# ScalarE's copies and evictions ahead of the latent exponentials, and VectorE's context rotation and statistics in pieces, in a two-layer decoder

## The chip, the cores and the metric

The kernel runs on one core of one Trainium2 chip. Five engines work side by side, each through its own queue in program order: TensorE (PE, matrix products and transpositions into eight PSUM banks), VectorE (DVE), ScalarE (ACT), GpSimd (POOL) and SyncE (SP, which issues the DMAs). They wait for one another by semaphores alone. The metric is the device time of one launch in microseconds.

## The reference

Two decoder layers, each with a self-attention, a second attention and a feed-forward part, and a layer norm over x plus the part's output behind each. The batch has 4 sequences of 256 tokens, width 256. The change lies in the second layer's two attentions:

```python
# causal attention (16 heads of 16), rotary embedding on q and k
scores = einsum('bhqd,bhkd->bhqk', q, k) / sqrt(HD)
attn = softmax(where(causal, -inf, scores))
x = layernorm(x + (attn @ v) @ Wo.T)
# latent attention: 16 heads, keys and values from a context of width 64
kv_rope = kv_c * cos + rotate_half(kv_c) * sin
q_r = q_big @ W_qr ; k_r = kv_rope @ W_kr
attn = softmax(q_r @ k_r.T)                     # (4, 16, 256, 256)
out = ((attn @ kv_rope) @ w_kc_kv.T) @ Wo.T
x = layernorm(x + out)
```

Before it stand a linear attention, a two-layer graph attention and a gated feed-forward with ternary weights; behind it a mixture of 8 experts with the two best.

## The kernel before

Everything is written by hand: each engine's program is a list of Python loops, and semaphores tie the engines together. There is no scheduler, so the order of the lines is the order of the instructions on that engine. All activations stay in SBUF, with 128 tokens to a tile (`T`, eight tiles) and 512 tokens to a half (`p`).

The causal attention (`stage_d` of each engine) works in steps k = 0 to 36; a step is a pair of heads of one sequence, 8 steps (`DP`) to a sequence. In step k TensorE computes the scores of pair k + 1 into two of three banks, turns two tiles of rotated heads, turns the probabilities of pair k - 2 (`turn`, ahead of which `keep_busy` multiplies ones by ones), and in odd steps mixes values (`mix`). VectorE takes the row minimum of the negated, masked scores of pair k (L1630), the reciprocal of the sums of pair k - 1 (L1644), and moves one turned head of pair k - 3 (L1650). ScalarE moves the other turned head (the eviction with the semaphore `d_eva`), then computes the exponentials of pair k (L1187). GpSimd divides by the sums (L1929). A score bank comes free when VectorE has taken its minimum, so TensorE's scores of pair k + 1, in step k, wait for the first minimum of VectorE's step k.

Other work is put into certain steps: at the end of VectorE's step 12 the rotation of the context (`context_rope`, eight instructions); in step 24 the statistics of the first half's rows for the layer norm behind this attention (`statistics(3, 0)`: four of L1324, four of L1327); in step 25 the scaling of these rows (`norm_scale`, L1351). The scaling waits for GpSimd's inverse root (`inverse_std`, L1857 and L1858), which stands in GpSimd's program between the divisions of steps 23 and 24. From step 24 on the queries of the latent attention are computed. TensorE multiplies them (L806); ScalarE copies the rounded part (`latent_queries`); VectorE subtracts it for the remainder (`query_rest`, L1585), and with that the bank is free for TensorE's next query.

The latent attention (`stage_e`) has 32 steps of a pair of heads, and its first steps overlap the last of the causal attention: TensorE's and VectorE's step k = 32 ends with latent step 0, ScalarE's step k = 33 holds latent step 0, and k = 34 latent step 1. In a latent step TensorE computes scores (L822) and the next query (L806), VectorE takes row maxima (L1682), ScalarE computes four exponentials (L1206) and then copies the query.

Of the kernel before, what the change touches and what calls it, by code (L numbers as in the profile page):

```python
# [31 lines left out]
ALU = mybir.AluOpType  # L32
# [4 lines left out]
B, S, D = 4, 256, 256  # L37
NPAIR = 2
TILES = B * S // P
# [18 lines left out]
DP = AH // 2  # L58
# [26 lines left out]
def build_decoder(nc, x, x_t, ctx_rows, ctx_t, wa, gat_w0, gat_w1, gat_a, gat_b, ffn1, ffn3, ffn2,  # L85
# [3 lines left out]
    with ctx:  # L89
# [38 lines left out]
        mrope = sb("mrope", [P, 2, 2, CTX])  # L128
# [854 lines left out]
        def _(act):  # L983
            def copy(dst, src, scale=1.0):
                return act.activation(dst, src, ACT.Copy, scale=scale)  # L985
# [161 lines left out]
            def stage_d():  # L1147
# [7 lines left out]
                for k in range(DP * B + 3):  # L1155
                    b, i = k // DP, k % DP
                    T = 2 * b + 2
                    if k >= DP * B:
                        latent_step(k - DP * B - 1)
                    if k == 3 * DP + 2:  # L1160
                        turn_context()
                    if k == 3 * DP + 4:
# [12 lines left out]
                    if n >= 0:  # L1175
                        act.wait_ge(d_pt, n + 1)
                        if n >= 8:
                            act.wait_ge(d_av, (n - 8) // 4 + 1)
                        copy(ptd[:, n % 8, :], bank[3 + n % 2][:, 0:384]).then_inc(d_eva, 1)
                    if k < DP * B:  # L1180
                        for n in (2 * k, 2 * k + 1):
                            act.wait_ge(d_max, n + 1)
                            if n >= 6:
                                act.wait_ge(d_pt, n - 5)
                            for s in range(2):
                                o, w = (0, P) if s == 0 else (P, 2 * P)
                                last = act.activation(pd[:, n % 6, o:o + w], ns_d[:, n % 3, o:o + w], ACT.Exp,  # L1187
                                                      bias=nmin_d[:, n % 6, s:s + 1], scale=-1.0,
                                                      accum_out=sum_d[:, n % 6, s:s + 1])
                            last.then_inc(d_exp, 1)  # L1190
# [88 lines left out]
            latent_step = stage_e()  # L1279
# [15 lines left out]
        def _(dve):  # L1295
            links = [0]

            def link(ins):

                links[0] += 1  # L1300
                ins.then_inc(dve_link, 1)
                dve.wait_ge(dve_link, links[0])
# [212 lines left out]
                if part == 2:  # L1515
                    last.then_inc(quant, 1)

            def context_rope():
                dve.wait_ge(ld["ctxr"], 16)
                dve.wait_ge(ld["mrope"], 16)  # L1520
                kv, hf = KVR[:, :, 0, :], CTX // 2
                dve.wait_ge(y_ready, 3 * TILES)
                for s in range(2):
                    dve.tensor_tensor(kv_cos[:, s::2, :], kv[:, s::2, :],
                                      mrope[:, 0, s, :].unsqueeze(1).broadcast_to([P, B, CTX]), ALU.mult)
                    for a in range(2):
                        last = dve.tensor_tensor(kv_sin[:, s::2, a * hf:(a + 1) * hf], kv[:, s::2, (1 - a) * hf:(2 - a) * hf],
                                                 mrope[:, 1, s, a * hf:(a + 1) * hf].unsqueeze(1).broadcast_to([P, B, hf]),
                                                 ALU.mult)
                link(last)  # L1530
                for a in range(2):
                    last = dve.tensor_tensor(KVR[:, :, a, :], kv_cos[:, :, :], kv_sin[:, :, :], ALU.add)
                last.then_inc(kvr_done, 1)

            def x_rest(p, banks=(6, 7)):

# [74 lines left out]
            def stage_d():  # L1611
# [7 lines left out]
                for k in range(DP * B + 5):  # L1619
# [38 lines left out]
                    if T < TILES:  # L1658
                        if i == 0:
                            rotate(*((T, 7) if b else (T + 1, 4)))  # L1660
                        if i == 1 and b:
                            rotate(T + 1, 6)
                    if k == DP + 4:
                        context_rope()
                    if k == 3 * DP:
                        statistics(3, 0)
                    if k == 3 * DP + 1:
                        norm_scale(3, 0)
                    if k >= DP * B:
# [406 lines left out]
```

## Time and profile before

| | |
|---|---|
| three runs | 658.74, 662.65, 663.8 us; median 662.65 |
| profiled execution, its own time | 661.11 us, of which the span is 659.3 us |
| busy share of the span | PE 93%, DVE 71%, ACT 59%, POOL 43% |
| causal attention | from about 245 us to 357 us, its last steps under the first latent ones |
| latent attention | from 355.7 us to about 509 us |
| mean granted TensorE clock | 0.979 of full speed |

A span is the time from the first instruction's start to the last one's end. Matmuls are pipelined and the ends shown for them are modelled, so two that follow each other overlap a little in the rows. Behind an instruction that had to wait, brackets give the engine's idle time before it and the engine and line that ended the wait.

### The profile page before, as it was taken

How to read it: one execution, taken by the hardware profiler on the slowest of the kernel's cores; microseconds unless marked ns; L12 is line 12 of the kernel's file. 1: busy time of each engine (PE TensorE's matmuls, PEld its weight loads, DVE VectorE, ACT ScalarE, POOL GpSimd, SP SyncE). 2: the span in 40 equal slices, each digit the busy share in tenths (PEclk: the TensorE clock that was granted, in tenths of full speed). 3: DMA queues.
4: the chain of work that ended last, by engine and by line, in shares of the span. 5: the costliest groups of instructions: out<-in, count | busy, mean ns of one | idle time of the engine just before them, and what ended most of it. 6: DMA issues, size and time to landing. Idle time of an engine off the chain costs nothing.

```text
span 659.3 us, 13678 instructions
## 1 busy us (share of the span) xinstructions
PE 612.7 (93%) x4556; PEld 488.1 (74%) x4556; DVE 469.4 (71%) x1476; ACT 386.7 (59%) x1160; POOL 284.2 (43%) x484
## 2 busy tenths in 40 slices
PE   9988879999979999989997889999999999999994
PEld 5676557878757667666676778887877888888883
DVE  2688998777967856868784687788686765555556
ACT  2487688979943548776875545655555654333221
POOL 2536676757722005544944744343463224222002
PEclk9999789999999999999999999999999999999997
DMA  8700004511040040000000000000001111000001
GB/s 246 255 1 2 1 1 94 166 32 66 1 161 1 0 177 16 2 2 2 1 2 1 1 2 2 1 1 1 2 1 50 48 49 49 2 0 1 1 1 64
DMA packets 7690, 24.84 MB, mean 38 GB/s; under 512 B 2141, under 2 KB 3101, under 8 KB 7005
## 3 DMA queue, kind: packets, MB, share of 16 engines
q1 hardware_dynamic: 7621, 23.97, 11.2%
q8 instruction: 37, 0.61, 0.4%
q14 instruction: 32, 0.26, 0.1%
HBM read 22.92 MB, written 1.05 MB: 36 GB/s over the span
## 4 chain that ended last, share of the span: by engine, by line
PE 69%; DVE 16%; ACT 7%; issue 6%; POOL 1%; DVEq 0%; POOLq 0%; ACTq 0%
PE bank L921 13%; PE bank L365 11%; PE bank L934 6%; PE bank L846 4%; PE bank L806 4%; PE bank L713 3%; PE bank L822 3%; PE bank L862 3%; DVE A L1454 3%; PE bank L362 2%; PE bank L406 2%; ACT A L1068 2%; ACT A L1206 2%; DVE A L1463 2%; PE bank L590 2%
## 5 line engine op out<-in xcount | busy, mean ns | idle before, releaser
L365 PE MATMUL bank<-ident,A 128*128 128x128 f32 x800 | 117.2, 280 | 14.4 <-POOL A L1906 8.3
L365 PEld LDWEIGHTS bank<-ident,A 128*128 128x128 f32 x800 | 91.5, 144 | 32.2 <-POOL A L1906 15.6
L1906 POOL TENSOR_SCALAR A<-A 128x256 f32<-128x256 f32 x128 | 83.2, 661 | 46.4 <-DVE A L1445 45.3
L1929 POOL TENSOR_SCALAR A<-A 128x256 f32<-128x256 f32 x128 | 59.3, 483 | 76.0 <-DVE A L1676 76.0
L1206 ACT ACTIVATE A<-bank,A 128x256 f32<-128x256 f32 x128 | 59.0, 473 | 56.1 <-DVE A L1682 56.1
L1929 POOL TENSOR_SCALAR A<-A,sum_d 128x128 f32<-128x128 f32 (+1 forms) x128 | 52.8, 434 | 54.4 <-DVE sum_d L1644 54.1
L921 PE MATMUL bank<-RF 128*128 128x512 f32 x288 | 67.7, 390 | 0.0
L1068 ACT ACTIVATE A<-A 128x256 f32<-128x256 f32 x128 | 63.5, 501 | 0.0
L921 PEld LDWEIGHTS bank<-RF 128*128 128x128 f32 x288 | 53.3, 188 | 10.6
L1258 ACT ACTIVATE A<-bank 128x512 f32<-128x512 f32 x32 | 19.0, 598 | 69.8 <-PE bank L921 69.8
L1187 ACT ACTIVATE A<-A,nmin_d 128x128 f32<-128x128 f32 (+1 forms) x128 | 56.4, 446 | 5.6 <-DVE nmin_d L1630 5.6
L1770 DVE TENSOR_TENSOR A<-A,bank 128x512 f32<-128x512 f32 x32 | 21.9, 687 | 53.0 <-ACT A L1258 28.0
L1056 ACT ACTIVATE A<-bank 128x512 f32<-128x512 f32 x64 | 37.8, 593 | 21.8 <-PE bank L514 18.8
L1454 DVE CUSTOM_DVE_ANT_0 A<-A 128x256 f32<-128x256 f32 x128 | 49.0, 419 | 0.0
L1682 DVE TENSOR_REDUCE A<-bank 128x2 f32<-128x512 f32 x64 | 42.6, 672 | 8.1 <-PE bank L822 8.0
L1630 DVE CUSTOM_DVE_ANT_0 A<-bank,tri 128x128 f32<-128x128 f32 (+1 forms) x128 | 38.6, 353 | 10.5 <-PE bank L713 9.1
L1937 POOL TENSOR_TENSOR RF<-MW,RF 128x1536 fp32r<-128x1536 f32 (+1 forms) x8 | 21.4, 2670 | 52.4 <-ACT RF L985 52.4
L1463 DVE COPY A<-bank 128x512 f32<-128x512 f32 x64 | 43.7, 684 | 0.1
L1857 POOL TENSOR_SCALAR veps<-mean_var 128x4 f32<-128x4 f32 (+1 forms) x13 | 4.1, 312 | 91.7 <-DVE mean_var L1327 61.8
L1689 DVE COPY A<-bank 128x512 f32<-128x512 f32 x64 | 41.0, 681 | 2.3 <-PE bank L365 2.3
L985 ACT ACTIVATE A<-bank 128x512 f32<-128x512 f32 (+3 forms) x58 | 25.9, 475 | 27.1 <-PE bank L406 17.3
L513 PE MATMUL bank<-R,RA 104*128 104x256 f32 x128 | 39.6, 331 | 0.2 <-ACT A L1056 0.2
(185 smaller groups left out, 1511.4 us busy)
## 6 DMA issues: line engine op xcount, KB each, us to landing
MW<-moe_dram SPq DMA_DIRECT2D x8, 768.0 KB, 4.3
MW<-ffn_dram SPq DMA_DIRECT2D x3, 768.0 KB, 16.4
MW<-m_q_dram SPq DMA_DIRECT2D x2, 1024.0 KB, 7.1
MW<-m_o_dram SPq DMA_DIRECT2D x1, 2048.0 KB, 9.7
MW<-m_kcq_dram SPq DMA_DIRECT2D x2, 768.0 KB, 6.6
XT<-x_t_dram SPq DMA_DIRECT2D x2, 512.0 KB, 5.3
X<-x_dram SPq DMA_DIRECT2D x1, 1024.0 KB, 13.6
WEa<-c_sel_dram SPq DMA_DIRECT2D x1, 832.0 KB
```

Of the source, the lines that this page charges most:

```text
L365: return pe.transpose(dst, src, ident[:])
L513: pe.matmul(to, sel_r[:, h, :], rows[:, j * S:(j + 1) * S], start=True, stop=False)
L921: last = pe.matmul(ps[:], w_[:, part, c, mc * P:(mc + 1) * P], x_[:, c, :], start=(i == 0), stop=(i == 5))
L1068: last = act.activation(pb[:, n % 4, s * S:(s + 1) * S], eb[:, n % 2, s * S:(s + 1) * S], ACT.Exp, bias=nmax_b[:, n % 4, s:s + 1], scale=-1.0,
L1187: last = act.activation(pd[:, n % 6, o:o + w], ns_d[:, n % 3, o:o + w], ACT.Exp, bias=nmin_d[:, n % 6, s:s + 1], scale=-1.0, accum_out=sum ...
L1206: last = act.activation(pe_[:, n % 6, s * S:(s + 1) * S], bank[n % 3][:, s * S:(s + 1) * S], ACT.Exp, bias=nmax_e[:, n % 6, s:s + 1], accu ...
L1454: last = dve.tensor_tensor_reduce(eb[:, n % 2, s * S:(s + 1) * S], nl[:, n % 2, s * S:(s + 1) * S], mask[lp % 2][:, 2 * j + s, :], 1.0, BI ...
L1463: dve.tensor_copy(ptb[n // 4 % 2][:, n % 4, :], bank[2 + n % 2][:]).then_inc(b_ev, 1)
L1682: dve.tensor_reduce(nmax_e[:, n % 6, :], bank[n % 3][:].rearrange("p (s n) -> p s n", s=2), AX.X, ALU.max, negate=True).then_inc(e_max, 1)
L1689: dve.tensor_copy((pte1 if n // 4 % 2 else pte0)[:, n % 4, :], bank[3 + n % 2][:]).then_inc(e_ev, 1)
L1906: last = pool.tensor_scalar(w, w, sum_b[:, n % 4, s:s + 1], 1.0, ALU.mult, ALU.mult)
L1929: last = pool.tensor_scalar(w, w, sums[:, n % ring, s:s + 1], 1.0, ALU.mult, ALU.mult)
```

## The change

It has three parts. In ScalarE's `stage_d`, the latent step (exponentials and its query copy) is called behind the query copies and the eviction of the same step, and not ahead of them. In VectorE's `stage_d`, the context rotation is cut into four pieces, at the end of steps 12, 13, 14 and 15. And the statistics of the first half's rows are taken as two halves of two tiles, in steps 20 and 24.

```diff
--- before.py
+++ after.py
@@ -1155,8 +1155,6 @@
                 for k in range(DP * B + 3):
                     b, i = k // DP, k % DP
                     T = 2 * b + 2
-                    if k >= DP * B:
-                        latent_step(k - DP * B - 1)
                     if k == 3 * DP + 2:
                         turn_context()
                     if k == 3 * DP + 4:
@@ -1177,6 +1175,8 @@
                         if n >= 8:
                             act.wait_ge(d_av, (n - 8) // 4 + 1)
                         copy(ptd[:, n % 8, :], bank[3 + n % 2][:, 0:384]).then_inc(d_eva, 1)
+                    if k >= DP * B:
+                        latent_step(k - DP * B - 1)
                     if k < DP * B:
                         for n in (2 * k, 2 * k + 1):
                             act.wait_ge(d_max, n + 1)
@@ -1515,22 +1515,27 @@
                 if part == 2:
                     last.then_inc(quant, 1)
 
-            def context_rope():
-                dve.wait_ge(ld["ctxr"], 16)
-                dve.wait_ge(ld["mrope"], 16)
+            def context_rope(piece):
                 kv, hf = KVR[:, :, 0, :], CTX // 2
-                dve.wait_ge(y_ready, 3 * TILES)
-                for s in range(2):
+                if piece == 0:
+                    dve.wait_ge(ld["ctxr"], 16)
+                    dve.wait_ge(ld["mrope"], 16)
+                    dve.wait_ge(y_ready, 3 * TILES)
+                if piece < 2:
+                    s = piece
                     dve.tensor_tensor(kv_cos[:, s::2, :], kv[:, s::2, :],
                                       mrope[:, 0, s, :].unsqueeze(1).broadcast_to([P, B, CTX]), ALU.mult)
                     for a in range(2):
-                        last = dve.tensor_tensor(kv_sin[:, s::2, a * hf:(a + 1) * hf], kv[:, s::2, (1 - a) * hf:(2 - a) * hf],
+                        last = dve.tensor_tensor(kv_sin[:, s::2, a * hf:(a + 1) * hf],
+                                                 kv[:, s::2, (1 - a) * hf:(2 - a) * hf],
                                                  mrope[:, 1, s, a * hf:(a + 1) * hf].unsqueeze(1).broadcast_to([P, B, hf]),
                                                  ALU.mult)
-                link(last)
-                for a in range(2):
-                    last = dve.tensor_tensor(KVR[:, :, a, :], kv_cos[:, :, :], kv_sin[:, :, :], ALU.add)
-                last.then_inc(kvr_done, 1)
+                    if piece == 1:
+                        link(last)
+                    return
+                last = dve.tensor_tensor(KVR[:, :, piece - 2, :], kv_cos[:, :, :], kv_sin[:, :, :], ALU.add)
+                if piece == 3:
+                    last.then_inc(kvr_done, 1)
 
             def x_rest(p, banks=(6, 7)):
 
@@ -1660,10 +1665,10 @@
                             rotate(*((T, 7) if b else (T + 1, 4)))
                         if i == 1 and b:
                             rotate(T + 1, 6)
-                    if k == DP + 4:
-                        context_rope()
-                    if k == 3 * DP:
-                        statistics(3, 0)
+                    if DP + 4 <= k < DP + 8:
+                        context_rope(k - DP - 4)
+                    if k in (2 * DP + 4, 3 * DP):
+                        row_statistics(3, 0, k // (3 * DP))
                     if k == 3 * DP + 1:
                         norm_scale(3, 0)
                     if k >= DP * B:
```

The first place is ScalarE's queue at the passage from the causal to the latent attention (steps 33 and 34). L1206 are the latent exponentials, `R<-bank` the query copies, `E<-bank` the evictions of turned probabilities.

```order
 L985 ACTIVATE R<-bank 128x256 x2
 L985 ACTIVATE E<-bank 128x384
-L1206 ACTIVATE A<-bank,A 128x256 x4
 L985 ACTIVATE R<-bank 128x256 x2
 L985 ACTIVATE E<-bank 128x384
 L1206 ACTIVATE A<-bank,A 128x256 x4
-L985 ACTIVATE R<-bank 128x256
-L985 ACTIVATE E<-bank 128x384
+L985 ACTIVATE E<-bank 128x384
+L1206 ACTIVATE A<-bank,A 128x256 x4
+L985 ACTIVATE R<-bank 128x256
 L1206 ACTIVATE A<-bank,A 128x256 x4
 L985 ACTIVATE R<-bank 128x256
```

The two query copies and the eviction of step 33 now stand ahead of latent step 0's four exponentials, and the eviction of step 34 ahead of latent step 1's; the single query copy of latent step 1 still follows its own exponentials.

The second place is VectorE's queue from the end of step 12. First as it was (L1656 moves the mixed values, L1630 is the next step's first minimum):

```order
L1656 COPY E<-bank 128x256
L1524 TENSOR_TENSOR Q<-KVR,mrope 128x4x64
L1527 TENSOR_TENSOR Q<-KVR,mrope 128x4x32 x2
L1524 TENSOR_TENSOR Q<-KVR,mrope 128x4x64
L1527 TENSOR_TENSOR Q<-KVR,mrope 128x4x32 x2
L1532 TENSOR_TENSOR KVR<-Q 128x8x64 x2
L1630 ISA A,nmin_d<-bank,tri 128x128
```

And as it is now, steps 12 and 13:

```order
L1661 COPY E<-bank 128x256
L1526 TENSOR_TENSOR Q<-KVR,mrope 128x4x64
L1529 TENSOR_TENSOR Q<-KVR,mrope 128x4x32 x2
L1635 ISA A,nmin_d<-bank,tri 128x128
...
L1655 COPY E<-bank 128x384
L1526 TENSOR_TENSOR Q<-KVR,mrope 128x4x64
L1529 TENSOR_TENSOR Q<-KVR,mrope 128x4x32 x2
L1635 ISA A,nmin_d<-bank,tri 128x128
```

Between the moved values and the next minimum stand three multiplications where eight instructions stood; the other three multiplications follow in step 13, and one addition each in steps 14 and 15 (the lines from here on are 2 to 5 higher than before).

The third place is VectorE's queue at the end of step 24, as it was:

```order
L1650 COPY E<-bank 128x384
L1656 COPY E<-bank 128x256
L1324 BN_STATS stat<-R 128x6 x4
L1327 BN_AGGR mean_var<-stat 128x2 x4
L1630 ISA A,nmin_d<-bank,tri 128x128
```

And as it is now:

```order
L1655 COPY E<-bank 128x384
L1661 COPY E<-bank 128x256
L1333 BN_STATS stat<-R 128x6 x2
L1336 BN_AGGR mean_var<-stat 128x2 x2
L1635 ISA A,nmin_d<-bank,tri 128x128
```

Two of each instead of four stand ahead of the minimum; the same four rows now also stand at the end of step 20.

## Rows read from the trace of the kernel before

**Rows 1.** The page, section 4: the chain that ended last, by engine.
```profile
PE 69%; DVE 16%; ACT 7%; issue 6%; POOL 1%; DVEq 0%; POOLq 0%; ACTq 0%
```

**Rows 2.** Timeline of TensorE, scores of pairs 14 to 16: start, length (us); last row the chain.
```profile
287.34 0.92 PE L713 MATMUL bank<-A 16*128 16x128 f32 x8 [1.97 <-DVE nmin_d L1630]
290.44 0.92 PE L713 MATMUL bank<-A 16*128 16x128 f32 x8
...
292.83 0.85 PE bank L713 x8
```

**Rows 3.** Timeline of VectorE, steps 12 to 16.
```profile
283.46 0.51 DVE L1524 TENSOR_TENSOR Q<-KVR,mrope 128x256 f32<-128x256 f32 x1
...
284.50 0.41 DVE L1524 TENSOR_TENSOR Q<-KVR,mrope 128x256 f32<-128x256 f32 x1
...
285.35 1.29 DVE L1532 TENSOR_TENSOR KVR<-Q 128x512 f32<-128x512 f32 x2
286.56 0.28 DVE L1630 CUSTOM_DVE_ANT_0 A<-bank,tri 128x128 f32<-128x128 f32 x1
...
288.26 0.29 DVE L1630 CUSTOM_DVE_ANT_0 A<-bank,tri 128x128 f32<-128x128 f32 x1
...
295.72 0.43 DVE L1317 TENSOR_TENSOR R<-bank,X 128x256 f32<-128x256 f32 x1 [2.59 <-PE bank L384]
```

**Rows 4.** Timeline of GpSimd: divisions in step 12 and of step 23, and the root.
```profile
282.52 1.91 POOL L1929 TENSOR_SCALAR A<-A,sum_d 128x128 f32<-128x128 f32 x4 [2.36 <-DVE sum_d L1644]
...
326.21 1.63 POOL L1929 TENSOR_SCALAR A<-A,sum_d 128x128 f32<-128x128 f32 x4
...
328.24 1.04 POOL L1858 TENSOR_TENSOR rstd<-veps,minus_half 128x4 f32<-128x4 f32 x1
```

**Rows 5.** Timeline of TensorE, scores of pairs 26 and 27.
```profile
328.31 0.92 PE L713 MATMUL bank<-A 16*128 16x128 f32 x8 [1.53 <-DVE nmin_d L1630]
...
331.86 0.38 PE L713 MATMUL bank<-A 16*128 16x128 f32 x2
```

**Rows 6.** Timeline of VectorE, end of step 24 to the start of step 26.
```profile
325.83 1.39 DVE L1324 BATCH_NORM_STATS2 stat<-R 128x6 f32<-128x256 f32 x4
...
327.56 0.26 DVE L1630 CUSTOM_DVE_ANT_0 A<-bank,tri 128x128 f32<-128x128 f32 x1
...
329.31 1.61 DVE L1351 TENSOR_SCALAR X<-R,mean_var,rstd 128x256 f32<-128x256 f32 x4
330.84 0.27 DVE L1630 CUSTOM_DVE_ANT_0 A<-bank,tri 128x128 f32<-128x128 f32 x1
```

**Rows 7.** The chain of waits, 355 to 368 us: start, length, what.
```profile
355.80 0.95 PE bank L822 x12
...
359.40 0.28 ACT R L985
...
360.61 0.95 PE bank L806 x6
361.56 1.84 PE bank L362 x10
363.40 1.62 PE bank L822 x8
...
367.67 0.28 ACT R L985
```

**Rows 8.** Timelines of VectorE, ScalarE and TensorE at the same passage.
```profile
356.74 1.29 DVE L1682 TENSOR_REDUCE A<-bank 128x2 f32<-128x512 f32 x2 [2.36 <-PE bank L822]
...
357.47 0.47 ACT L1206 ACTIVATE A<-bank,A 128x256 f32<-128x256 f32 x1 [4.08 <-DVE A L1682]
...
365.34 0.82 PE L365 MATMUL bank<-ident,A 128*128 128x128 f32 x6
...
367.82 0.51 ACT L985 ACTIVATE E<-bank 128x384 f32<-128x384 f32 x1
```

**Rows 9.** Windows there: stretch, length, busy PE, PEld, DVE, ACT, POOL, granted clock.
```profile
362.00:363.00 1.00, 1.00 (x7) 1.00 (x6) 0.00 (x0) 0.00 (x0) 0.04 (x1) 0.50 0.00 0
```

## The prediction

> **What bounds the kernel now.** The chain of waits says that TensorE carries 69% of the span, VectorE 16% and ScalarE 7% [rows 1]. An engine that TensorE does not wait for is therefore worth nothing, and the change touches only VectorE and ScalarE. So I went along TensorE's timeline through the causal attention (its steps k = 0 to 36 run from 245 us to about 380 us) and looked for idle time just where the diff has moved something. There are three places.
>
> At 287.34 TensorE has been idle for 1.97 us before the scores of pair 14, and VectorE ended the wait [rows 2]. At 328.31 it has been idle for 1.53 us, again for VectorE [rows 5]. The largest is the passage from this stage to the latent attention. There the chain leaves TensorE at 356.75, goes through VectorE's row maxima, ScalarE's exponentials and a ScalarE copy at 359.40, and comes back at 360.61 [rows 7]. TensorE does nothing in these 3.9 us. Behind that its clock is granted at 0.50, the 1.2 GHz level, until about 365 us [rows 9].
>
> **The context rotation in four pieces.** All of it now runs at the end of VectorE's step 12, from 283.46 to the next minimum at 286.56 [rows 3]: 3.10 us. TensorE goes on 287.34 - 286.56 = 0.78 us after VectorE begins that minimum. It was ready at 287.34 - 1.97 = 285.37.
> - Step 12 keeps the first three multiplications, and they are through at 284.50. The minimum starts there, TensorE could go on at 285.28, and the stall of 1.97 us is gone.
> - Do the other pieces bring it back? A plain step of VectorE lasts 288.26 - 286.56 = 1.70 us [rows 3], and piece 1 lasts 285.35 - 284.50 = 0.85. So step 14 begins at 284.50 + 1.70 + 0.85 = 287.05 and releases TensorE at 287.83. TensorE needs 290.44 - 287.34 = 3.10 us from one scores to the next [rows 2] and comes at 285.37 + 3.10 = 288.47. The margin is 0.64.
> - Piece 2 is one addition of 1.29 / 2 = 0.65. Step 15 begins at 289.40 and releases TensorE at 290.18. The following distance is 2.4 us (290.44 to 292.83, [rows 2]), so TensorE comes at about 290.85. The margin is again over 0.6.
> - Piece 3 falls into step 15, behind which VectorE waits 2.59 us for TensorE's output projection at 295.72 [rows 3]. It is covered. Without that cover it would cost 0.65.
>
> The term is **1.97 us**. Its bounds are 0 (the pieces stall TensorE as the block did) and 1.97, since nothing else is removed there. I take the upper end, because both margins are three quarters of a piece.
>
> One thing works against it. The first multiplication takes 0.51 us and its twin 0.41 [rows 3], and GpSimd divides beside the first one only. GpSimd's four divisions last 1.91 us there and 1.63 elsewhere [rows 4]. Now pieces 1 and 2 will run beside divisions too, at 0.1 to 0.2 us extra for each, which the margins hold.
>
> The Trainium skill (SBUF — State Buffer, section "SBUF: two separate sides") has a harder rule: a VectorE instruction with two SBUF inputs and a GpSimd instruction that reads SBUF lock each other out for a whole instruction. The row agrees that the two disturb each other, but its 0.10 us is not a whole division. By the rule the term would be about 1.4 us instead of 1.97; that is the third rival.
>
> **The statistics in two halves.** The block of eight instructions lasts from 325.83 to 327.56, 1.73 us [rows 6]. Half of it moves to step 20. The half that stays should take 0.87 plus some 0.05 for its own link, so VectorE's next minimum starts 0.8 us earlier and the 1.53 us stall shrinks to about 0.7. But this is mostly given back one step later. VectorE's scaling of the rows waits for GpSimd's inverse root. GpSimd is busy with divisions until 326.21 + 1.63 = 327.84 and finishes the root at 328.24 + 1.04 = 329.28 [rows 4], and the scaling starts at 329.31 [rows 6]. Earlier statistics don't bring GpSimd there sooner. So the scaling and the minimum at 330.84 stay where they are. That minimum releases TensorE at 330.84 + 0.78 = 331.62, where it now comes at 331.86 [rows 5]. The term is **0.24 us**, bounds 0 and 0.8. The moved half (0.92) lies in step 20. That step has the same work as step 14, whose piece of 0.65 left over 0.6, so I cost it at nothing; without that slack it would be at most 0.9.
>
> **ScalarE's order at the passage.** No instruction is added, no semaphore is new, and no DMA moves. ScalarE now waits 4.08 us before its first latent exponential [rows 8]. The copies of the last two queries (heads 6 and 7 of the first batch) and the eviction of probability 61 wait only for TensorE work that is done before the first latent scores, so all three fit into that wait. The exponentials still start at 357.47, when the row maximum comes.
> - Gain: VectorE's two remainders of these queries need the copies. Now the first copy is over at 359.68 and TensorE starts 0.93 later [rows 7]. In the new order VectorE itself is the last: its two row maxima end at 356.74 + 1.29 = 358.03 [rows 8]. So TensorE starts at about 358.03 + 0.9 = 358.93, **1.68 us** earlier, and idles 2.2 us instead of 3.9.
> - Loss: the eviction of probability 63 now stands ahead of the next pair's exponentials, and it waits for TensorE's turn of that head, which comes behind the second scores. Those scores end at 365.02 [rows 7], the turn at 365.34 + 0.82 = 366.16 [rows 8], 1.14 later. The eviction holds ScalarE some 0.4 more (0.51 long, [rows 8]). The exponentials could have started 0.7 behind the scores, after the row maximum, and now start about 1.55 behind. Queued behind them is the copy at 367.67 [rows 7], for which VectorE and then TensorE wait. So **0.83 us** is lost on the path.
>
> Net **0.85 us**. Bounds: -0.83 if the earlier copies free nothing; +1.68 if the eviction's wait hides; and 1.43 on top if the clock holds (next part).
>
> **Sum.** 1.97 + 0.24 + 0.85 = 3.06 us. Against the profiled execution's own 661.11 us that is 658.05. This execution lies 1.5 us under the median of the three runs shown (662.65) and within their 658.74 to 663.8. I keep its base: **658.0 us**.
>
> **The rivals.**
> - *Forecast, 0.45*: the three terms hold, and the clock still falls once behind the shorter gap. 658.0.
> - *The clock stays at 2.4 GHz, 0.30.* At the low level ten filler matmuls take 1.84 us and the scores 1.62, where the scores before the gap take 0.95 [rows 7]. Scaled alike the fillers need 1.08, so 0.76 + 0.67 = 1.43 us come on top: 656.6. For it: the gap of 1.97 us at 287 is followed by no fall (TensorE's matmuls there are as short as before). Against it: 2.2 is longer than 1.97, and the wait of the exponentials adds a second idle spell shortly behind.
> - *VectorE and GpSimd block each other for whole instructions, 0.10.* Three multiplications of piece 1, each behind one division of 1.63 / 4 = 0.41, cost 1.2 us against a margin of 0.64. TensorE stalls 0.6, so 658.6. The 0.10 us of the one row that shows it speaks against it.
> - *The reorder on ScalarE gives nothing, 0.08.* The wait for the turn takes back what the copies gave, because at the low clock the turn, too, is slow. Then 1.97 + 0.24 remain: 658.9; with the full 0.83 as a loss, 659.7.
> - *Slower, 0.07.* Through the latent steps behind 366 us TensorE waits a little in many steps, and work that arrives earlier meets the clock's falls elsewhere. Each additional fall costs 1.43 us, so from the third on (3 x 1.43 = 4.29 against 3.06) the kernel is slower than before: 662.3. The spread of 5 us among the runs before, with nothing changed, speaks for such a size; that nothing in the change makes these steps wait longer speaks against it.
>
> The range goes from the kept clock and the bounds (1.97 + 0.8 + 1.68 + 1.43 = 5.9, so 655.2; a further us for the spread of the runs) to no net gain: 654.2 to 661.3. A measurement of this kernel tells about 1% (6.6 us) from no change. All cases but the tails lie within it: faster by over 1% 0.10 (the kept clock and one or two falls fewer elsewhere), within 1% 0.87, slower 0.03.
>
> **What would show it.** The scores of pairs 14, 15 and 16 should follow without TensorE idle. The wait at 328 should be about 0.7 us, and VectorE should then wait for the inverse root. At the passage TensorE's gap should be 2.2 us, and the copies should stand ahead of ScalarE's first exponential. The second pair's exponentials should start at the end of an eviction and not of a row maximum. The granted clock behind the gap decides between the first two cases. I am wrong if TensorE stalls before pairs 14 to 16, if its gap at the passage stays near 3.9 us, or if time appears behind 380 us, where no order is changed.

## The result: 1% faster, in the range, by twice the sum

The changed kernel takes 655.12 us (median of four runs, 654.51 to 657.35); the kernel before, beside it, 663.22 us (four runs, 658.74 to 664.32). The ratio is 0.9896, interval [0.9853, 0.994]. Six more runs beside eleven of before gave 653.84 against 661.17 us, ratio 0.9893 [0.986, 0.9926]. The gain is about 7 us. The time lies in the predicted range and the direction is right, but the forecast gain was 3.06 us, and 1.0 to 1.1% lies just beyond what I had called "within 1%".

The profiled execution of the changed kernel took 657.35 us, its span 655.5 with a mean granted clock of 0.984 (before: 659.3 and 0.979). The chain by engine, from its page, answers to [rows 1]:

```profile
PE 67%; DVE 18%; issue 7%; ACT 6%; DMA 1%; POOL 1%; DVEq 0%; POOLq 0%; SPq 0%; ACTq 0%
```

TensorE still carries the span. (Times in the two profiles are each counted from their own start, so the same work stands at somewhat different times in them.) Its timeline at the three places (start, length, idle time before with its releaser) answers to [rows 2, 5, 7]:

```profile
286.67 0.92 PE L713 MATMUL bank<-A 16*128 16x128 f32 x8
289.77 0.92 PE L713 MATMUL bank<-A 16*128 16x128 f32 x8
292.09 0.92 PE L713 MATMUL bank<-A 16*128 16x128 f32 x8
...
326.86 0.92 PE L713 MATMUL bank<-A 16*128 16x128 f32 x8 [0.75 <-DVE nmin_d L1635]
...
359.06 0.36 PE L806 MATMUL bank<-RF,WCr 128*128 128x256 f32 x1 [2.13 <-DVE RD L1590]
359.84 1.28 PE L362 MATMUL bank<-ones 128*128 128x128 f32 x10
...
364.69 0.39 PE L822 MATMUL bank<-RF,RD 64*128 64x256 f32 x2 [0.80 <-ACT A L1206]
```

The scores of pairs 14, 15 and 16 come without idle time, where pair 14 had waited 1.97 us. The second wait is 0.75 instead of 1.53, and the gap of 3.9 us is 2.13. The last row is the new wait of the next pair, for ScalarE's exponentials.

VectorE's timeline answers to [rows 3, 6]:

```profile
285.86 0.28 DVE L1635 CUSTOM_DVE_ANT_0 A<-bank,tri 128x128 f32<-128x128 f32 x1
...
287.50 0.41 DVE L1526 TENSOR_TENSOR Q<-KVR,mrope 128x256 f32<-128x256 f32 x1
287.83 0.68 DVE L1529 TENSOR_TENSOR Q<-KVR,mrope 128x128 f32<-128x128 f32 x2
288.55 0.29 DVE L1635 CUSTOM_DVE_ANT_0 A<-bank,tri 128x128 f32<-128x128 f32 x1
...
295.05 0.76 DVE L1317 TENSOR_TENSOR R<-bank,X 128x256 f32<-128x256 f32 x2 [1.93 <-PE bank L384]
...
328.60 1.60 DVE L1351 TENSOR_SCALAR X<-R,mean_var,rstd 128x256 f32<-128x256 f32 x4 [0.80 <-POOL rstd L1863]
```

The minimum behind piece 0 starts at 285.86, and the scores of pair 14 follow 0.81 us later, at 286.67. Piece 1 of the rotation takes 288.55 - 287.50 = 1.05 us; the last piece is covered, since a wait of 1.93 for TensorE is still there behind it. The scaling now waits 0.80 us for the inverse root. Beside piece 1 GpSimd divides, four divisions in 1.98 us:

```profile
287.23 1.98 POOL L1934 TENSOR_SCALAR A<-A,sum_d 128x128 f32<-128x128 f32 x4 [1.43 <-DVE sum_d L1649]
```

ScalarE's timeline at the passage answers to [rows 8]:

```profile
354.47 0.38 ACT L985 ACTIVATE R<-bank 128x256 fp32r<-128x256 f32 x1 [0.88 <-PE bank L806]
355.18 0.39 ACT L985 ACTIVATE R<-bank 128x256 fp32r<-128x256 f32 x1 [0.32 <-PE bank L806]
356.06 0.49 ACT L985 ACTIVATE E<-bank 128x384 f32<-128x384 f32 x1 [0.49 <-PE bank L365]
357.69 0.47 ACT L1206 ACTIVATE A<-bank,A 128x256 f32<-128x256 f32 x1 [1.14 <-DVE A L1687]
...
363.14 0.49 ACT L985 ACTIVATE E<-bank 128x384 f32<-128x384 f32 x1 [3.52 <-PE bank L365]
363.52 0.47 ACT L1206 ACTIVATE A<-bank,A 128x256 f32<-128x256 f32 x1
365.32 0.40 ACT L985 ACTIVATE R<-bank 128x256 fp32r<-128x256 f32 x1
```

Both copies and an eviction stand ahead of the first exponential, and the second pair's exponentials start at the end of an eviction (the row of 363.14), which had waited 3.52 us for TensorE's turn.

The windows (stretch, length, busy time of PE, PEld, DVE, ACT, POOL, granted clock, DMA share, GB/s) answer to [rows 9]:

```profile
328.00:329.00 1.00, 1.00 (x6) 1.00 (x5) 0.40 (x2) 0.79 (x5) 0.91 (x2) 0.50 0.00 0
360.00:361.00 1.00, 1.00 (x11) 0.93 (x9) 0.00 (x0) 0.00 (x0) 0.47 (x2) 1.00 0.00 0
362.00:363.00 1.00, 1.00 (x10) 0.86 (x8) 0.94 (x3) 0.00 (x0) 0.08 (x1) 1.00 0.00 0
```

Behind the passage the clock is now granted in full, at 2.4 GHz. At 328, behind the shortened second wait, it is at 1.2 GHz, where before had it in full:

```profile
329.00:332.00 3.00, 3.00 (x37) 2.30 (x36) 2.94 (x14) 2.85 (x12) 2.16 (x5) 1.00 0.00 0
```

**Stage by stage.** The four stretches between landmarks of TensorE's timeline are, in us (the second execution is that of `changed_again`, below):

| from, to | before | after | after, second execution |
|---|---|---|---|
| first causal scores (L713), first output projection (L384) | 49.64 | 47.61 | 47.60 |
| that, first latent scores (L822) | 62.11 | 63.00 | 61.80 |
| that, last output projection (L384) | 26.41 | 24.00 | 23.96 |
| that, first expert matmul (L921) | 130.43 | 128.84 | 128.87 |

The first stretch holds the rotation: 2.03 us. The second holds the statistics: 0.31 us where the clock holds, hidden by the fall at 328 in the profiled execution. The third holds ScalarE's order: 2.45 us. The fourth has no changed order; it gained 1.57 because before's clock fell at 460.7 and neither of the others did.

**A measure of the clock.** The low level is half of the high one. So (1 - mean granted clock) x 2 x span is the time that an execution spent at 1.2 GHz; I call it its low time, and one unbroken stretch at the low level a fall. Every run lists span and clock. Over 35 runs of before, low time went from 20 to 33 us, and the span followed it: span = 648.2 + 0.42 x low time, correlation 0.97. A fall of 3.4 us, as behind the passage in before, thus costs about 1.43 us, the price of [rows 7]. By this line a run has a span at zero low time, which is what the order of the work is worth, and the rest is the clock. The other kernels with 12 runs or more have slopes of 0.29 to 0.54, so where low times differ by 8 us, the difference "at zero" is good to about 1 us.

### The profile page after: what moved, and what is told of

The parts are those of the page before. It is cut to its first block, busy times and chain, and to the rows that moved or that the text cites. A ratio compares the mean times of both kernels' runs of the same rounds, so it can differ in the third digit from the quotient of the medians.

```text
span 655.5 us, 13678 instructions
## 1 busy us (share of the span) xinstructions
PE 610.9 (93%) x4556; PEld 488.2 (74%) x4556; DVE 469.1 (72%) x1476; ACT 387.1 (59%) x1160; POOL 284.4 (43%) x484
## 3 DMA queue, kind: packets, MB, share of 16 engines
HBM read 22.92 MB, written 1.05 MB: 37 GB/s over the span
## 4 chain that ended last, share of the span: by engine, by line
PE 67%; DVE 18%; issue 7%; ACT 6%; DMA 1%; POOL 1%; DVEq 0%; POOLq 0%; SPq 0%; ACTq 0%
PE bank L921 13%; PE bank L365 11%; PE bank L934 6%; PE bank L846 4%; PE bank L806 4%; PE bank L713 4%; DVE A L1454 3%; PE bank L822 3%; PE bank L862 3%; DVE A L1463 2%; PE bank L406 2%; DVE X L1351 2%; PE bank L590 2%; PE bank L362 2%; ACT A L1206 2%
## 5 line engine op out<-in xcount | busy, mean ns | idle before, releaser
L365 PEld LDWEIGHTS bank<-ident,A 128*128 128x128 f32 x800 | 91.7, 144 | 32.9 <-POOL A L1911 16.1
L1206 ACT ACTIVATE A<-bank,A 128x256 f32<-128x256 f32 x128 | 59.0, 474 | 48.2 <-DVE A L1687 48.1
L921 PE MATMUL bank<-RF 128*128 128x512 f32 x288 | 67.7, 390 | 0.0
L921 PEld LDWEIGHTS bank<-RF 128*128 128x128 f32 x288 | 53.3, 188 | 10.6
L985 ACT ACTIVATE A<-bank 128x512 f32<-128x512 f32 (+3 forms) x58 | 25.8, 474 | 29.3 <-PE bank L406 19.5
```

The lines of the kernel that those rows point to most:

```text
L365: return pe.transpose(dst, src, ident[:])
L921: last = pe.matmul(ps[:], w_[:, part, c, mc * P:(mc + 1) * P], x_[:, c, :], start=(i == 0), stop=(i == 5))
L1206: last = act.activation(pe_[:, n % 6, s * S:(s + 1) * S], bank[n % 3][:, s * S:(s + 1) * S], ACT.Exp, bias=nmax_e[:, n % 6, s:s + 1], accu ...
```

## The experiments

All means of span and low time are over the runs of one kernel; "at zero" is the mean span less 0.42 x the mean low time. Each ratio is to the runs of before in the nearest row above it, which ran beside it.

| kernel | median us | ratio, interval | low time | at zero |
|---|---|---|---|---|
| before, 35 runs | 660.83 | | 25.3 | 648.2 |
| rope_pieces_only | 658.72 | 0.9971 [0.9951, 0.9992] | 25.8 | 646.2 |
| act_order_only | 657.99 | 0.9966 [0.994, 0.9992] | 23.1 | 647.1 |
| stats_halves_only | 661.45 | 1.0008 [0.9983, 1.0032] | 26.6 | 648.4 |
| fillers_in_gap_old_order | 658.23 | 0.9982 [0.9958, 1.0006] | 20.4 | 648.7 |
| before, 11 other runs, same chip | 661.17 | | 25.3 | 648.9 |
| changed_again | 653.84 | 0.9893 [0.986, 0.9926] | 17.2 | 644.7 |
| changed_fillers_in_gap | 653.32 | 0.9883 [0.9854, 0.9912] | 16.1 | 644.9 |
| changed_eviction_63_behind | 653.79 | 0.9887 [0.9858, 0.9915] | 19.6 | 643.6 |
| changed_scaling_step_26 | 654.47 | 0.9901 [0.9872, 0.9929] | 19.4 | 644.7 |
| before, 26 runs, another chip | 659.43 | | 23.4 | 648.4 |
| fillers_in_three_waits_old_order | 658.09 | 0.9965 [0.9946, 0.9983] | 18.8 | 647.9 |
| changed_without_stats_halves | 656.61 | 0.9956 [0.9934, 0.9978] | 22.3 | 645.6 |
| act_order_and_fillers_pair_14 | 657.63 | 0.9972 [0.9949, 0.9994] | 22.1 | 647.2 |
| best_of_parts | 652.72 | 0.9897 [0.9876, 0.9918] | 17.4 | 643.6 |

### Each part alone

**The rotation's pieces** in the kernel before (the call; `context_rope` itself is as in the change):

```diff
-if k == DP + 4: context_rope()
+if DP + 4 <= k < DP + 8: context_rope(k - DP - 4)
```

> Only the context rotation in four pieces; ScalarE's order and the statistics as before. Theory of the steps: TensorE's idle 1.97 us before the scores of pair 14 is gone and nothing replaces it, so from the first scores to the output projection (28 us later) the trace is 2.0 us shorter than before, and the time falls by 2 us (ratio 0.997) but for the clock's falls. Rival (VectorE and GpSimd block each other for whole instructions): a multiplication beside GpSimd's divisions grows by 0.4 us, TensorE idles 0.6 us before pair 15, and the stretch is only 1.4 us shorter. The passage to the latent attention must look as before: 3.9 us idle and a fall of the clock to 0.50 behind it.

The first stretch is 47.60 us, 2.04 less, as in the changed kernel. At zero low time the span is 2.0 shorter, and the median 2.1. The term of 1.97 holds, and alone it brings no more. The passage has its gap of 3.90 us, as expected, and the clock falls there, this time for 6.8 us. It also falls for 3.4 us behind the wait of 1.53 before pair 26, where before's profiled execution had no fall:

```profile
327.00:329.00 2.00, 2.00 (x12) 1.48 (x15) 1.94 (x11) 0.89 (x2) 1.05 (x4) 0.50 0.00 0
358.00:363.00 5.00, 4.34 (x22) 4.15 (x24) 1.05 (x4) 0.38 (x1) 0.93 (x2) 0.50 0.00 0
```

**ScalarE's order:** `latent_step` behind the eviction, in the kernel before.

```diff
-if k >= DP * B:
-    latent_step(k - DP * B - 1)
 ... (the step's eviction)
+if k >= DP * B:
+    latent_step(k - DP * B - 1)
```

> Only ScalarE's new order at the passage; rotation and statistics as before. Theory of the steps: TensorE's gap falls from 3.9 to about 2.15 us, the second pair's exponentials wait for the eviction of probability 63 (0.8 us lost), net 0.85 us; if the clock stays at 1.00 behind the gap, another 1.4, together 2.3 to 2.4 as in the changed kernel's trace. So a time 0.9 to 2.4 us under before (ratio 0.9965 to 0.9985). Rival (the clock's falls, not the order, made the measured 8 us): the same net, but the clock falls in about as many stretches as before, and the time lies within 1 us of before.

The third stretch is 23.96 us, 2.45 less than before's, and the ratio 0.9966. In this profiled execution the wait before pair 14, which this kernel still has, was followed by a fall. TensorE's row, then the windows:

```profile
287.40 1.55 PE L713 MATMUL bank<-A 16*128 16x128 f32 x8 [1.97 <-DVE nmin_d L1630]
```

```profile
287.00:288.00 1.00, 0.60 (x6) 0.63 (x8) 1.00 (x8) 0.71 (x3) 0.01 (x1) 0.77 0.00 0
288.00:291.00 3.00, 3.00 (x16) 2.35 (x14) 1.63 (x10) 1.75 (x7) 2.31 (x6) 0.50 0.00 0
294.00:297.00 3.00, 3.00 (x15) 2.35 (x13) 1.42 (x10) 0.60 (x1) 0.86 (x3) 0.50 0.02 5
298.00:299.00 1.00, 1.00 (x9) 0.62 (x6) 0.00 (x0) 1.00 (x6) 0.00 (x0) 1.00 0.00 0
```

The clock is low from 287.5 to 297.8, and the first stretch takes 54.40 us instead of 49.64. The same wait of 1.97 us in before's profiled execution had no fall behind it:

```profile
287.00:288.00 1.00, 0.66 (x8) 0.55 (x8) 1.00 (x8) 0.77 (x3) 0.07 (x1) 1.00 0.00 0
```

The same wait in the same place is thus followed by a fall in one execution and not in another (the kernels differ only in ScalarE's order, some 65 us later). A single trace of before had not told me that.

**The halves of the statistics** in the kernel before:

```diff
-if k == 3 * DP: statistics(3, 0)
+if k in (2 * DP + 4, 3 * DP): row_statistics(3, 0, k // (3 * DP))
```

> Only the statistics in two halves; rotation and ScalarE's order as before. Theory of the steps: TensorE's wait before the scores of pair 26 falls from 1.53 to about 0.75 us, VectorE then waits 0.8 us for GpSimd's inverse root, and 0.24 us remain one step later: the time is the same as before (ratio 0.9996). Rival (the earlier statistics free more than the next scores): 0.8 us or more remain at the first latent scores.

TensorE's rows for pairs 26 and 27:

```profile
325.98 0.93 PE L713 MATMUL bank<-A 16*128 16x128 f32 x8 [0.75 <-DVE nmin_d L1630]
...
330.00 0.92 PE L713 MATMUL bank<-A 16*128 16x128 f32 x8 [0.41 <-DVE nmin_d L1630]
```

The wait of 1.53 became 0.75, and 0.41 of it comes back at the next scores: the second stretch is 61.78 us, 0.33 less. The first stretch is 49.65, so the half that was moved to step 20 costs nothing. The time does not move.

**Fillers in the gap of the passage**, old order. They keep TensorE busy while it waits:

```diff
 scores(0)
+keep_busy(15, 2)
 latent_queries(1, 0, 7)
```

> The kernel before with 15 filler products of the ones behind the first latent scores, where TensorE idles 3.9 us; nothing else moves. They add 3.3 us of TensorE work inside the gap. Theory (the clock's fall behind the gap costs 1.43 us): the gap shrinks to about 0.6 us, the clock stays at 1.00 behind it, and the time from the first latent scores to the second falls by 1.3 to 1.5 us, with no change of any order; ratio 0.998. Rival (the low clock is hidden under waits of VectorE and ScalarE): the clock stays at 1.00, but the second pair's exponentials start as late as before, gain under 0.3 us.

TensorE's rows, then a window:

```profile
354.96 3.62 PE L362 MATMUL bank<-ones 128*128 128x128 f32 x30
358.93 0.36 PE L806 MATMUL bank<-RF,WCr 128*128 128x256 f32 x1 [0.35 <-DVE RD L1586]
359.71 1.28 PE L362 MATMUL bank<-ones 128*128 128x128 f32 x10
```

```profile
361.00:364.00 3.00, 2.94 (x38) 2.22 (x40) 1.35 (x3) 1.34 (x6) 1.21 (x3) 1.00 0.00 0
```

With the order unchanged and the gap filled, the clock holds and the third stretch is 25.03 us: 1.38 less, against 1.43 from [rows 7]. So of the 2.43 that it gained in the changed kernel, 1.38 is the clock and 2.43 - 1.38 = 1.05 the order.

**What this leaves open.** The three recorded ratios multiply to 0.9971 x 0.9966 x 1.0008 = 0.9945, about 3.6 us. The changed kernel has 0.989. Alone, the parts have low times of 23 to 27 us; together they have 17 to 20. By the column "at zero" the parts alone give 2.0, 1.1 and -0.2 us and all together 3.5, so most of the missing half lies in the clock.

### The changed kernel with one thing altered

**The same kernel again**, no edit:

> The changed kernel once more, in more rounds, beside the same kernel before. Theory of the steps: the parts measured alone add up, 2.0 us for the rotation, 0.3 for the statistics and 2.4 for ScalarE's order with the clock kept, 4.7 us in all, so a ratio of 0.993 (656 us beside 660.8). Rival (the first measurement of 8 us is what the change is worth, and the parts alone miss an interplay): ratio 0.989 to 0.990, 654 us.

The ratio of 0.9893 is what the rival expected; the theory's 0.993 is outside the interval. Its profiled execution had its only low stretch between the start and the tail at 73.7 us (6.8 long). The wait of 0.75 us, behind which the first execution had its fall, ends at 323.01 here, and the clock stays up behind it:

```profile
324.00:327.00 3.00, 2.62 (x32) 2.02 (x32) 2.25 (x9) 2.28 (x8) 2.59 (x5) 1.00 0.00 0
```

**Fillers in the gap of 2.13 us** as well (`+keep_busy(9, 2)` behind `scores(0)`).

> The changed kernel with 9 filler products of the ones behind the first latent scores, where TensorE still idles 2.1 us; they take 2.0 us, so they delay nothing. Theory (the clock behind this gap falls in some executions and not in others): the trace shows 1.00 behind the gap, and the time falls by the share of executions that had the fall times 1.4 us, 0 to 0.7 us under the changed kernel (ratio 0.992 to 0.993 to before). Rival (a gap of 2.1 us always keeps the clock): no difference to the changed kernel.

The ratio is 0.9883 [0.9854, 0.9912], not to be told from the changed kernel's. Nothing more is seen to be won here, which fits a clock that mostly holds behind this gap anyway (the count stands below).

**Eviction 63 behind the next exponentials.** It takes away the loss in the term on ScalarE:

```diff
 (at the step's start)
+if k == DP * B + 2: latent_step(1)
 (at its end)
-if k >= DP * B: latent_step(k - DP * B - 1)
+if k == DP * B + 1: latent_step(0)
```

> The changed kernel with one move taken back: the eviction of probability 63 stands behind latent step 1's exponentials and query copy again, while step 33 keeps its new order. Theory of the steps (the eviction's wait for TensorE's turn holds the exponentials for 0.8 us): they start 0.04 us behind the row maximum, TensorE's wait of 0.80 us before the third scores is gone, and the second latent step comes 0.8 us earlier; time 0.8 us under the changed kernel (ratio 0.9915 to 0.992 to before). Rival (the query copy or VectorE is the later wait anyway): the exponentials start earlier, but TensorE's next query product starts as late as in the changed kernel, no gain.

ScalarE's rows:

```profile
360.54 0.47 ACT L1208 ACTIVATE A<-bank,A 128x256 f32<-128x256 f32 x1 [3.17 <-DVE A L1689]
...
362.61 0.51 ACT L985 ACTIVATE E<-bank 128x384 f32<-128x384 f32 x1
```

The exponentials wait for the row maximum again, TensorE's 0.80 is gone, and the third stretch is 23.23 us, 0.73 less. So the loss was real: 0.73 where I had 0.83. The median shows nothing of it: this kernel had 19.6 us of low time, the changed one 17.2, and the difference of 2.4 x 0.42 = 1.0 covers it. In its profiled execution all the low time lies in the first 100 us and at the end, where nothing was changed.

**The scaling in step 26**, where the root is ready:

```diff
-if k == 3 * DP + 1: norm_scale(3, 0)
+if k == 3 * DP + 2: norm_scale(3, 0)
```

> The changed kernel with the scaling of the first half's rows one step later on VectorE (step 26 instead of 25). Theory of the steps (VectorE waits 0.80 us for GpSimd's inverse root, which gives back most of the statistics' gain): this wait is gone, the minimum of pair 26 starts 2.3 us earlier, and the causal attention ends 0.5 us earlier than in the changed kernel where the clock stays up. Rival (TensorE's transposition of the scaled rows in step 27 waits instead): a new wait of 0.5 us or more there, no gain or a loss.

VectorE no longer waits for the root, but a short new wait of TensorE takes part of it. VectorE's row, then TensorE's:

```profile
328.52 1.79 DVE L1351 TENSOR_SCALAR X<-R,mean_var,rstd 128x256 f32<-128x256 f32 x4
```

```profile
332.15 1.16 PE L365 MATMUL bank<-ident,X 128*128 128x128 f32 x8 [0.23 <-DVE KVT L1585]
```

The second stretch is 61.54 us where the changed kernel's second execution has 61.80, a gain of 0.26 instead of the 0.5 expected; the median does not show it.

### Whose is the clock's part?

**Fillers in all three waits, old order:**

```diff
+if k == DP + 5: keep_busy(8, 6)
+if k == 3 * DP + 1: keep_busy(6, 7)
 scores(k + 1)
 ...
 scores(0)
+keep_busy(15, 2)
```

> The kernel before, every order as it was, with filler products of the ones in TensorE's three waits: 8 before the scores of pair 14 (1.8 of 1.97 us), 6 before those of pair 26 (1.3 of 1.53 us), 15 behind the first latent scores (3.3 of 3.9 us). Theory (half of the changed kernel's gain is the clock, which falls behind these waits): no step becomes shorter by its order, but the time at the low clock, by the granted clock of all timed runs, falls from about 25 us to about 17, as in the changed kernel, and at 0.42 us per us the time falls by 3.4 us, ratio 0.995. Rival (the parts gain more together because of their order, and the clock has only the passage's fall): as with the fillers in the passage alone, low time 20 us, ratio 0.998.

TensorE's rows at the three places:

```profile
287.39 0.92 PE L713 MATMUL bank<-A 16*128 16x128 f32 x8 [0.18 <-DVE nmin_d L1635]
...
328.37 0.92 PE L713 MATMUL bank<-A 16*128 16x128 f32 x8 [0.19 <-DVE nmin_d L1635]
...
360.66 0.36 PE L810 MATMUL bank<-RF,WCr 128*128 128x256 f32 x1 [0.35 <-DVE RD L1590]
```

The scores start no earlier; TensorE is only no longer idle ahead of them. Mean low time went from 23.4 to 18.8 us and the mean span from 658.27 to 655.82. Of these 2.45 us the low time accounts for 4.6 x 0.42 = 1.9. The ratio, 0.9965 [0.9946, 0.9983], lies between the two theories' 0.995 and 0.998 and leaves both open; and the fillers in the passage alone had lowered the mean low time as much (25.3 to 20.4). So the means show that idle time, and not the order of the work, costs this low time, but not that the first two waits have a share in it. The single runs say more; they are counted below.

**The changed kernel without the statistics' halves** (`statistics(3, 0)` whole at `k == 3 * DP` again).

> The changed kernel with the statistics of the first half in one block again; rotation in pieces and ScalarE's new order stay. Theory of the steps (the halves are worth 0.3 us): the wait before the scores of pair 26 is 1.53 us again, 0.33 us are lost, and the clock may fall behind it in some executions: low time 17 to 20 us, time 0.3 to 1.5 us above the changed kernel, ratio 0.990 to 0.992 to before. Rival (the three parts are needed together for the 7 us): ratio 0.994 to 0.995, as the two parts alone add up.

TensorE's row at the second place:

```profile
326.02 0.92 PE L713 MATMUL bank<-A 16*128 16x128 f32 x8 [1.53 <-DVE nmin_d L1635]
```

The ratio is 0.9956 [0.9934, 0.9978], close to the rival's. Mean low time is 22.3 us. The part that gains nothing alone seems worth about 0.6% beside the other two, roughly, since the two kernels ran on different chips and the nearer ends of their intervals are 0.08% apart. It shortens the last of the three long waits. The profiled execution had no fall behind the wait of 1.53; four of the nine runs have low times of 24.9 to 28.9 us, which the changed kernel never had.

**ScalarE's order with fillers before pair 14** (`act_order_only` and `if k == DP + 5: keep_busy(8, 6)`).

> ScalarE's new order alone, and 8 filler products in TensorE's wait before the scores of pair 14, where in the profile of ScalarE's new order alone the clock fell for 10.2 us; rotation and statistics as before. Theory (the wait of 1.97 us before pair 14 is followed by falls of the clock in part of the executions, and this is what the parts alone lose against all together): no fall near 287 us, low time 18 to 19 us instead of 23 us, time 1.5 to 2 us under ScalarE's new order alone, ratio 0.994. Rival (that fall was of this one execution): low time and time as for ScalarE's new order alone, ratio 0.9966.

The theory failed: the ratio is 0.9972, no better than without fillers. TensorE's rows, then windows:

```profile
287.08 0.92 PE L713 MATMUL bank<-A 16*128 16x128 f32 x8 [0.18 <-DVE nmin_d L1632]
...
328.07 1.52 PE L713 MATMUL bank<-A 16*128 16x128 f32 x8 [1.53 <-DVE nmin_d L1632]
```

```profile
329.00:332.00 3.00, 3.00 (x16) 2.48 (x13) 2.80 (x14) 1.89 (x6) 1.96 (x5) 0.50 0.00 0
363.00:365.00 2.00, 2.00 (x12) 1.77 (x11) 0.00 (x0) 0.00 (x0) 0.19 (x1) 0.50 0.00 0
```

This execution has no fall at 287, but then before's profiled execution had none there either. The clock is low for 6.8 us behind the wait of 1.53 at 328, and again for 3.4 us from 362.4, behind the gap of 2.13 at the passage. So with one wait filled, falls behind the others still take the gain; that filling it sent them there is not shown.

**The best parts together:** the eviction behind, the scaling in step 26, `keep_busy(9, 2)` in the gap and `if k == 3 * DP + 1: keep_busy(3, 7)`.

> The changed kernel with the eviction of probability 63 behind latent step 1 again (0.73 us in the trace), the scaling of the rows one step later (0.25 us), 9 fillers in the passage's gap and 3 before the scores of pair 26. Theory of the steps: 1.0 us under the changed kernel in the trace from the first scores of the causal attention on; low time 16 to 17 us; ratio 0.987. Rival (the start and the clock's falls in the graph attention swamp it): ratio as the changed kernel's, 0.989.

From the first causal scores to the last output projection it takes 132.37 us where the second execution of the changed kernel takes 133.36: the 0.99 expected. The ratio, 0.9897 [0.9876, 0.9918], is not to be told from the changed kernel's. At zero low time both this kernel and the one with only the eviction behind lie 1.1 us under the changed one; if that is a gain, it is under 0.2%, and these runs don't show it in the time.

**Counted by runs.** Every run lists its granted clock. A clock below 0.984, that is a low time of 22 us or more, occurs in:

| TensorE's waits before pair 14, before pair 26 and at the passage | kernels | runs below 0.984 |
|---|---|---|
| all three long: 1.97, 1.53, 3.90 | before (35, 11 and 26 runs) | 58 of 72 |
| 3.90 and one of the other two | `rope_pieces_only`, `stats_halves_only` | 20 of 24 |
| passage 2.13 or filled, 1.97 or 1.53 or both left | `act_order_only` 6 of 12, `fillers_in_gap_old_order` 5 of 12, `changed_without_stats_halves` 4 of 9, `act_order_and_fillers_pair_14` 5 of 12 | 20 of 45 |
| all three shortened or filled | changed (10 runs), its three variants (18), `best_of_parts` (6), `fillers_in_three_waits_old_order` (12) | 0 of 46 |

The last kernel of the last row has the old order and only fillers: 0 of 12, where before, beside it on the same chip, has 19 of 26. So long waits that are left bring low time to part of the runs, the wait of 1.53 alone, beside a gap of 2.13, to four of nine. For the wait of 1.97 alone there is only the one profile shown above.

The 14 profiled executions show the places. The clock fell in or behind the gap of 3.90 in 3 of 3 of them, behind that of 2.13 in 1 of 7, and at the filled passage in 0 of 4; behind 1.97 in 1 of 4; behind 1.53 in 2 of 6; behind 0.75 in 1 of 6. The rest of their low time, 13.6 to 21.3 us in each, lies in the first 100 us and at the end (before has one more fall, at 460.7). The changed kernel's mean of 17.2 us is thus about what those other places have without any fall in the causal attention. The third such fall at the old passage, that of `stats_halves_only`:

```profile
360.00:363.00 3.00, 3.00 (x20) 2.58 (x18) 0.00 (x0) 0.00 (x0) 0.14 (x1) 0.50 0.00 0
```

## Why the prediction was right in its terms and half the size

- **The rotation, 1.97:** right. The stretch gave 2.03, alone 2.04, and no idle time came back before pairs 14 to 16. Piece 1 took 1.05 instead of 0.85, the 0.2 of disturbance that I had taken from the rows. The rule of the Trainium skill (SBUF — State Buffer, section "SBUF: two separate sides") would, by my estimate, have made it some 1.2 longer than 0.85; the trace does not agree, for GpSimd's four divisions ran beside it in 1.98 us against 1.63, and the stall that the rule would have brought did not come. What I did not say is how little room pair 14 itself had: by my own figures TensorE was ready at 285.37 and released at 285.28, 0.09 us, and in the trace it is 286.67 - (285.86 + 0.78) = 0.03. By these figures any more work ahead of that minimum would have cost time.
- **The statistics, 0.24:** right, 0.31 to 0.33. The wait was 0.75 against about 0.7, and VectorE waited 0.80 for the root. Its worth beside the other parts, through the clock, I had missed.
- **ScalarE's order, 0.85:** right, 1.05 without the clock. The gap was 2.13 against 2.2. The loss through eviction 63 was 0.73 against 0.83, shown by its removal.
- **The sum, 3.06:** at zero low time the changed kernel is 3.5 us shorter (648.2 to 644.7), and the three stretches give 2.03 + 0.33 + 1.05 = 3.4. The stretches are the firmer of the two.
- **The likeliest case, "the clock still falls once behind the shorter gap":** this step failed. The clock held behind the gap in both traces of the changed kernel, and in six of the seven profiled executions with a gap of 2.13 us. The rival "the clock stays at 2.4 GHz" with its 1.43 was right there: the fillers in the old gap gained 1.38.
- **Its size was still too small, 4.5 against 7.** Mean low time fell from 25.3 to 17.2 us, which at 0.42 is 3.4 us (over all ten runs of the changed kernel, with the 19.9 of the first four, to 18.3 and by 2.9 us). That is two falls of 1.43 or somewhat more, where the rival has one. I had given "the kept clock and one or two falls fewer elsewhere" a chance of 0.10, because I read the falls off one execution: it showed none at 287 and at 328, so I priced the waits there as idle time alone. Other executions fall there: behind 1.97 in one of four profiles, behind 1.53 in two of six.
- **The argument "for" the kept clock was no evidence.** I set 2.2 us beside a wait of 1.97 that no fall had followed. `act_order_only` shows a fall of 10.2 us behind that same wait.
- **The range held partly by luck.** Its lower end was built from the kept clock and from bounds of 0.8 and 1.68 that did not come true, together 655.2, and only the further us for the spread takes in the 655.12. What filled that place were, by the low times, falls elsewhere, mostly at the other two waits, which no term of the sum has.

What is shown: each part's own time in the trace; the clock's 1.4 us at the passage; and that filling the three waits lowers the low time without moving the work, while kernels that leave one or two of them long have it in part of their runs. Not shown is why a given execution falls behind one wait and not behind another. The product of the parts (0.9945) also rests on intervals of some 0.25% each, so the size of the interplay is known only roughly; the kernel without the halves supports it, as its interval lies outside that of the changed kernel, measured on another chip, and outside that of `best_of_parts`, measured on the same. The fall at 460.7, where no order is changed, was absent in both executions of the changed kernel; I have no experiment on it.

## What to carry to other kernels

Price a wait of the engine that bounds the kernel twice: its idle time, and what the clock may do behind it, and look at several executions before calling a wait harmless. Compute low time from span and granted clock of every run; it separates what an order is worth from what the clock gives, to about 1 us here. Small waits that share one stage should be tested together: with one or two of them left long, 20 of 45 runs still had the extra low time, with all three treated none of 46.

## What the runs showed of the hardware

- Waits of TensorE of 0.75, 1.53, 1.97 and 2.13 us were followed by the 1.2 GHz level, for 3.4 to 10.2 us, in 1 of 6, 2 of 6, 1 of 4 and 1 of 7 profiled executions; with the wait of 3.90 us the level came, during it or behind it, in 3 of 3. The same kernel (the changed one) fell behind 0.75 in one execution and not in the next.
- The span followed low time with 0.42 us for each us over 35 runs of one kernel, and its range of 20 to 33 us, at that rate, makes 5.5 of the 6.1 us between the fastest and the slowest of them.
- Filler products in a wait, which compute nothing, were worth 1.38 us behind the passage.
- Three multiplications of VectorE with both inputs in SBUF took 1.05 us beside GpSimd's divisions and 0.85 alone, and four of these divisions 1.98 against 1.63: both slowed a little, and no wait of one for a whole instruction of the other shows.
